# Causal convolution as TensorE products, scans in place, and a new order of products in a state-space mixer with a mixture of experts behind it

## The chip, the cores and the metric

The kernel runs on one core of a Trainium2 chip. The metric is the device time of one execution in microseconds. Everything is float32 in the part that changes.

## The reference, cut to what matters

Two layers with a residual each: a Mamba-like mixer over (2, 2048, 256), then a mixture of 16 experts. Only the mixer changes.

```python
xz = inputs @ W_in                      # 256 -> 2 x 512
x, z = split(xz)
x = silu(causal_depthwise_conv(x, conv_w, 4 taps) + conv_b)
dt_in, Bm, Cm = split(x @ W_x)          # 256, 16, 16
dt = softplus(dt_in @ W_dt + b_dt)
# for each of 16 states s, over time:
#   h[s] = exp(dt * A[:, s]) * h[s] + dt * Bm[s] * x
#   y   += Cm[s] * h[s]
y = (y + x) * silu(z)
out = y @ W_out
```

## The kernel before

The 4096 tokens are cut into 8 chunks of 512 time steps (TC). A chunk has the 512 inner channels as 4 tiles of 128 partitions (IB = 4) and 4 time tiles of 128 (TT = 4). `body` runs `chunk(q)` on each engine for q = -2 to 8, and each chunk has 16 steps, one for each state s. In one step the engines work on chunk q's states (`units`), on the output of chunk q-1 (`post`), on the inputs of chunk q+1 (`pre`), and on the layer norm of chunk q+2 (`ahead`). The order within an engine is written out by hand, and semaphores join the engines.

What happens for state s of chunk q:
- GpSimd, `b_times_du` (L461): `db = du * B[s]`, 128x2048, in a ring of 4 buffers. Then `c_times_h` (L471) for state s-2: the late time tiles of h times C, in place.
- ScalarE, `decay` (L633): `dx = exp(dt * A)`, one 128x512 activation into PSUM for each channel tile, in two buffers, so `decay` i waits for scan i-2. Between the decays it copies finished products out of the two `mm` banks (`evacuate`, lists EVAC_A, EVAC_M, EVAC_B). It also keeps the last column of each state (`keep_carry`).
- VectorE, `scan` (L893): four scans of 128x512 for each state, h from dx and db, in a ring of 3 h buffers. Between them `add_state` (L850) adds C times the turned h to the sum y, one instruction for each time tile. VT = 2 tiles are always added in this way, and in the 8 states of SPLIT a third.
- TensorE, `turn_state` (L724): transposes those time tiles of h into the two hT banks. `sum_state` (L742): adds the remaining tiles, already multiplied by C on GpSimd, into `acc`. The rest of its work is products (`product`, lists MID and END), each into one of two banks by BANK. A product waits until the one before in its bank is evacuated.

In `product` xi0 to xi3 are the x half of `W_in` for the next chunk, z0 to z3 the z half, bc, dti and dt the products with `W_x` and `W_dt`, uT, yT, xnT and xhT transposes, out the product with `W_out`, rt the router.

The convolution before: ScalarE copies an xi product into `conv` with the last tap as its scale (L658), and VectorE adds the three other taps with `tap` (L884), 12 instructions for each chunk between the scans of states 3 to 6. The last tap frees the bank. `keep_spill` on GpSimd (L493 to L498) carries the three columns of overlap to the next chunk. In state 7 ScalarE loads another table, makes `u = silu(conv)` and `zg = silu(zg)`, and loads the first table again. `softplus_exp` and `softplus_log` (L616, L622), the dt and du products on GpSimd (L443, L452) and then the first db follow. At the start, chunk q = -1 does this preparation with no states to hide it.

Of the kernel before, what the change touches and what calls it, by code (L numbers as in the profile page):

```python
# [25 lines left out]
P = 128  # L26
# [5 lines left out]
def mixer_moe(nc, x, w_in, conv_w, conv_b, w_x, w_dt, b_dt, a_log, w_out,  # L32
# [30 lines left out]
    with ExitStack() as ctx:  # L63
# [52 lines left out]
        conv_begun = sem("conv_begun")  # L116
        taps_added = sem("taps_added")
        spilled = sem("spilled")
# [35 lines left out]
        SPLIT = (7, 8, 9, 10, 11, 12, 13, 14)  # L154
# [13 lines left out]
        def added(q, s, t):  # L168
# [12 lines left out]
        EVAC_A = [[], ["uT0", "uT1"], [], ["xi0"],  # L181
                  ["xi1"], ["xi2"], ["xi3"], [],
                  ["z0", "bc"], [], ["ct"], ["dt1"],
                  ["dt3"], ["z1"], ["rt1"], []]
        EVAC_B = [[], [], ["yT2", "yT3"], ["out0"],
                  ["out1"], ["out2"], ["out3"], [],
                  ["dti0"], ["dti1"], ["dt0"], ["dt2"],
                  ["xhT1"], ["z2"], ["z3"], ["xnT0", "xnT1"]]
        BANK = dict(uT0=0, uT1=1, yT0=0, yT1=1, yT2=0, yT3=1, xi0=0, out0=1, xi1=1, out1=0, xi2=0, out2=1, xi3=1,
                    out3=0, z0=0, bc=1, dti0=0, dti1=1, ct=0, dt0=1, dt1=0, dt2=1, dt3=0, xhT0=1, xhT1=0, z1=1,  # L190
                    rt0=0, z2=1, rt1=0, z3=1, xnT0=0, xnT1=1)
        EVAC_M = [["yT0", "yT1"] if s == 2 else ["xhT0"] if s == 12 else ["rt0"] if s == 13 else [] for s in range(NS)]
# [49 lines left out]

        def ring(q, s):

            return (q * NS + s) % 3

        NDB = 4

        def ahead_ring(q, s):

            return (q * NS + s) % NDB
# [18 lines left out]
        with ExitStack() as part1:  # L270
# [27 lines left out]
            dt_log = conv  # L298
            dt = [sb1(f"dt{k}", [P, IB, TC]) for k in range(2)]
# [4 lines left out]
            db = [sb1(f"db{k}", [P, IB, TC]) for k in range(NDB)]  # L304
            h = [sb1(f"h{k}", [P, IB, TC]) for k in range(3)]
# [18 lines left out]
            with nc.Block() as block:  # L324
# [73 lines left out]
                def _(pool):  # L398
# [4 lines left out]
                    pool.memset(conv[:, :, TC:], 0.0).then_inc(carry_zeroed, 1)  # L403
# [4 lines left out]
                    pool.wait_ge(carry_zeroed, 4)  # L408
# [3 lines left out]
                    def chunk(q):  # L412
# [6 lines left out]
                        for s in range(NS):  # L419
# [6 lines left out]
                            if pre and s == 7:  # L426
                                keep_spill(q, nxt)
# [6 lines left out]
                            if ahead and s == 13:  # L434
# [10 lines left out]
                            if ahead and s == 14:  # L445
                                newton(nt_in, mv_in, guess_in, c * 2 + 2, norm_in, c * 7 + 1)
# [8 lines left out]
                    def b_times_du(q, par, s):  # L455
# [4 lines left out]
                        wait(pool, scan_done, scans(q, s - NDB))  # L460
                        pool.tensor_tensor(db[ahead_ring(q, s)][:], du[par][:],  # L461
# [26 lines left out]
                    def keep_spill(q, nxt):  # L488

                        a = q + 1  # L490
                        for k in range(IB):
                            evacuated(pool, q, f"xi{k}")
                        pool.tensor_tensor(conv[:, :, 0:SPILL], conv[:, :, 0:SPILL], spill[nxt][:], ALU.add  # L493
                                           ).then_inc(spilled, 1)
                        pool.wait_ge(spilled, a * 3 + 1)
                        pool.tensor_scalar(spill[nxt][:], conv[:, :, TC:], 1.0, None, ALU.mult).then_inc(spilled, 1)
                        pool.wait_ge(spilled, a * 3 + 2)
                        pool.memset(conv[:, :, TC:], 0.0).then_inc(spilled, 1)  # L498

# [11 lines left out]
                def _(act):  # L511
# [11 lines left out]
                    act.wait_ge(a_ready, 2)  # L523

                    def chunk(q):
# [7 lines left out]
                        for s in range(NS):  # L533
# [12 lines left out]
                            if s == 7 and (pre or units):  # L546

                                act.preload_act_table_set(SILU_SET)
                                if pre:
                                    act.wait_ge(spilled, (a + 1) * 3)  # L550
                                    act.activation(u[:], conv[:, :, 0:TC], ACT.Silu).then_inc(u_ready, 1)  # L551
                                if units:
                                    evacuated(act, q - 1, "z0")
                                    evacuated(act, q - 1, "z3")
                                    act.activation(zg[par][:], zg[par][:], ACT.Silu).then_inc(zg_ready, 1)
# [7 lines left out]
                            if post and s == 10:  # L563
                                act.wait_ge(norm_mid, p * 7 + 7)
                                act.wait_ge(xhat_stored, q * 16)
                                for t in range(TT):
                                    act.activation(xhat[:, t, :], x1[:, t, :], ACT.Identity,
                                                   scale=nt_mid[:, 6, t:t + 1], bias=nt_mid[:, 7, t:t + 1]
                                                   ).then_inc(xhat_ready, 1)
                            if pre and s == 11:  # L570
                                softplus_exp(q, a, 0)
                            if pre and s == 12:
                                softplus_exp(q, a, 1)
                            if ahead and s == 13:
# [12 lines left out]
                            if units:  # L587
                                decay(q, par, s, 2)
                            for name in wanted(EVAC_M[s], q):
                                evacuate(q, name)  # L590
                            if units:
                                decay(q, par, s, 3)

                            for name in wanted(EVAC_B[s], q):
                                evacuate(q, name)
                            if pre and s == 11:
                                softplus_log(a, 0)
                            if pre and s == 12:
                                softplus_log(a, 1)
                            if ahead and s == 14:  # L600
                                normalise_in(c, (2, 3))
# [998 lines left out]
```

## Time and profile before

| | before |
|---|---|
| median of 3 runs | 1340.11 us (1339.73 to 1340.16) |
| the profiled execution | 1340.03 us, of which the span is 1338.3 us |
| busy of the span: VectorE | 1158.6 us, 87% |
| GpSimd | 1048.4 us, 78% |
| TensorE, matmuls | 970.0 us, 72% |
| ScalarE | 779.4 us, 58% |
| mean granted TensorE clock | 0.879 of full speed |

Three stretches are to be told apart: the preparation up to the first scan at 71.6 us, the mixer's eight chunks from there to about 1060 us, and the routing and the experts behind. Shares over the whole span mix them, so the rows below are of windows and of single stretches.

### The profile page before, as it was taken

What the parts mean: (1) busy time and instruction counts of PE and PEld (TensorE: products, weight loads), DVE (VectorE), ACT (ScalarE), POOL (GpSimd) and SP (SyncE); (2) the same over time, 40 slices, a digit from 0 to 9 for tenths busy, and PEclk for the clock granted to TensorE, in tenths of its full rate; (3) what the DMA queues carried; (4) which work ended last, traced back from release to release, by engine and by line L of the source; (5) the groups of instructions that cost most, each with busy time, mean ns of one, the idle gap of its engine ahead of it and who ended that gap; (6) DMA issues with size and microseconds to landing.
All of it is one profiled execution on the core that took longest, in us unless ns stands there. A gap on an engine that the chain in (4) does not pass through costs nothing. (4 is left out here: it accounts for less than half of the span.)

```text
span 1338.3 us, 15727 instructions
## 1 busy us (share of the span) xinstructions
PE 970.0 (72%) x5193; PEld 675.1 (50%) x5193; DVE 1158.6 (87%) x1518; ACT 779.4 (58%) x1372; POOL 1048.4 (78%) x580
## 2 busy tenths in 40 slices
PE   4856868776876777687758777776756525899996
PEld 1333446445543644464445446444644413689995
DVE  3088899999999999999999999999999188799995
ACT  3545655685577567556855775675564210588884
POOL 1398799889898988997898989899996000578884
PEclk9978978997999799889979997998867756999998
DMA  3111212221122212122221221132121060477762
GB/s 116 49 60 48 61 53 74 72 84 64 59 66 80 75 48 90 56 75 67 90 64 60 65 79 58 47 91 69 59 75 49 32 251 0 157 234 242 244 180 33
DMA packets 72901, 116.30 MB, mean 87 GB/s; under 512 B 11722, under 2 KB 50292, under 8 KB 68596
## 3 DMA queue, kind: packets, MB, share of 16 engines
q1 hardware_dynamic: 65396, 106.38, 24.2%
q0 software_dynamic: 7168, 8.66, 3.5%
q8 instruction: 41, 0.67, 0.2%
q10 hardware_dynamic: 256, 0.26, 0.1%
q14 instruction: 40, 0.33, 0.1%
HBM read 101.64 MB, written 13.37 MB: 86 GB/s over the span
## 5 line engine op out<-in xcount | busy, mean ns | idle before, releaser
L893 DVE TENSOR_TENSOR_SCAN h<-dx,carry,db 128x512 f32<-128x512 f32 x512 | 637.3, 1270 | 82.1 <-POOL db L461 43.0
L461 POOL TENSOR_TENSOR db<-du,bb 128x2048 f32<-128x2048 f32 x128 | 580.0, 4532 | 1.6
L633 ACT ACTIVATE dx<-dt,a_sb 128x512 f32<-128x512 f32 x512 | 346.7, 688 | 272.2 <-DVE h L893 271.6
L724 PE MATMUL hT<-ident,h 128*128 128x128 f32 x1280 | 222.5, 314 | 249.1 <-DVE h L893 140.6
L724 PEld LDWEIGHTS hT<-ident,h 128*128 128x128 f32 x1280 | 161.4, 158 | 339.0 <-DVE h L893 192.9
L471 POOL TENSOR_TENSOR h<-h,cc 128x1024 f32<-128x1024 f32 (+1 forms) x128 | 232.6, 1817 | 25.5 <-ACT carry L627 25.4
L850 DVE SCALAR_TENSOR_TENSOR y<-hT,c_tok,y 128x512 f32<-128x512 f32 x296 | 214.5, 727 | 0.0
L742 PE MATMUL acc<-ident,h 128*128 128x128 f32 x768 | 121.1, 301 | 3.3 <-POOL h L471 3.3
L742 PEld LDWEIGHTS acc<-ident,h 128*128 128x128 f32 x768 | 105.3, 159 | 31.0 <-issue 23.3
L817 PE MATMUL mm<-u,w_x_sb 128*128 128x512 f32 (+1 forms) x192 | 99.6, 670 | 15.8 <-ACT u L551 15.8
L1390 POOL DMA_INDIRECT xe<-xhat_dram,idx_all x32 | 41.9, 1311 | 84.2 <-POOLq L1076 69.8
L884 DVE SCALAR_TENSOR_TENSOR conv<-mm,vecs,conv 128x512 f32<-128x512 f32 x96 | 70.7, 738 | 12.5 <-ACT conv L658 12.3
L1524 DVE TENSOR_TENSOR w_lo<-raw,w_hi 128x1024 bf16<-128x1024 f32 x64 | 76.6, 1220 | 2.1 <-ACT w_hi L1436 1.2
L1407 POOL DMA_INDIRECT out_dram<-ye,idx_all x32 | 59.9, 1870 | 21.0 <-issue 12.5
L817 PE MATMUL mm<-w_in_sb,xnT 128*128 128x512 f32 x128 | 69.2, 667 | 5.8 <-ACT zg L678 3.5
L1466 PE MATMUL hb<-xeT_hi,w_hi 128*128 128x256 bf16 x256 | 69.8, 273 | 1.5 <-DVE xeT_lo L1518 1.5
L1466 PE MATMUL yb<-w_hi,hid_lo 128*128 128x256 bf16 x256 | 69.8, 273 | 0.0
L1466 PE MATMUL yb<-w_lo,hid_hi 128*128 128x256 bf16 x256 | 69.8, 273 | 0.0
L1466 PE MATMUL hb<-xeT_lo,w_hi 128*128 128x256 bf16 x256 | 69.8, 273 | 0.0
L1466 PE MATMUL yb<-w_hi,hid_hi 128*128 128x256 bf16 x256 | 69.8, 273 | 0.0
L1466 PE MATMUL hb<-xeT_hi,w_lo 128*128 128x256 bf16 x256 | 69.8, 273 | 0.0
L1448 ACT ACTIVATE hid<-hb,b_cols 128x256 f32<-128x256 f32 x128 | 52.8, 463 | 27.4 <-PE hb L1466 27.4
(203 smaller groups left out, 1573.9 us busy)
## 6 DMA issues: line engine op xcount, KB each, us to landing
bb<-b_scratch SPq DMA_DIRECT2D x128, 256.0 KB, 3.4
raw<-in_L_ffn_fc_weight_dram SPq DMA_DIRECT2D x32, 1024.0 KB, 6.3
cc<-b_scratch SPq DMA_DIRECT2D x128, 128.0 KB, 2.9
x_in<-in_L_attn_inputs_dram SPq DMA_DIRECT2D x8, 512.0 KB, 4.7
x_res<-in_L_attn_inputs_dram SPq DMA_DIRECT2D x8, 512.0 KB, 4.8
out_dram<-x_res SPq DMA_DIRECT2D x8, 512.0 KB, 4.0
xhat_dram<-xhat SPq DMA_DIRECT2D x8, 512.0 KB, 4.0
b_all<-in_L_ffn_fc_bias_dram SPq DMA_DIRECT2D x1, 2048.0 KB, 20.6
```

The lines of the kernel that those rows point to most:

```text
L461: pool.tensor_tensor(db[ahead_ring(q, s)][:], du[par][:], bb[s % NBB][:].unsqueeze(1).broadcast_to([P, IB, TC]), ALU.mult).then_inc(db_rea ...
L471: pool.tensor_tensor(late, late, cc[s % NCC][:, (first - VT) * P:].unsqueeze(1).broadcast_to([P, IB, (TT - first) * P]), ALU.mult).then_in ...
L633: act.activation(dx[i % 2][:], dt[par][:, i, :], ACT.Exp, scale=a_sb[:, i, s:s + 1]).then_inc(da_ready, 1)
L724: last = pe.transpose(hT[(n - 1) % 2][:, i * P:(i + 1) * P], h[ring(q, s)][:, i, t * P:(t + 1) * P], ident[:])
L742: last = pe.matmul(acc[t - VT][:, i * P:(i + 1) * P], h[ring(q, s)][:, i, t * P:(t + 1) * P], ident[:], start=False, stop=s == NS - 1, is_ ...
L817: last = pe.matmul(dst, lhsT(j), rhs(j), start=(j == 0), stop=(j == n - 1))
L850: dve.scalar_tensor_tensor(out=dst, in0=bank[:], scalar=scalar, in1=y[:, t, :], op0=ALU.mult, op1=ALU.add).then_inc(y_added, 1)
L884: done = dve.scalar_tensor_tensor(out=conv[:, tile, begin:begin + TC], in0=bank[:], scalar=vecs[:, j * IB + tile:j * IB + tile + 1], in1=c ...
L893: dve.tensor_tensor_scan(h[ring(q, s)][:, i, :], dx[i % 2][:], db[ahead_ring(q, s)][:, i, :], carry[:, par, s, i:i + 1], ALU.mult, ALU.add ...
L1407: pool.indirect_dma_start(out=out_flat, out_offset=bass.IndirectOffsetOnAxis(ap=column(e, half), axis=0), in_=ye[e % 2][half][:], in_offse ...
L1466: last = pe.matmul(out, a(x), b(y), start=start and i == 0, stop=stop and i == 2)
L1524: dve.tensor_tensor(piece(w_lo[e % 2], n), piece(raw[e % 3], n), piece(w_hi[e % 2], n), ALU.subtract).then_inc(lo_first if e == 0 else lo_ ...
```

## The change

- The convolution becomes products. VectorE makes 16 diagonal matrices `tap_diag` once, at the very start, ahead of its first layer norm. The product cv of a channel tile is four matmuls of 128x512 with shifted slices of `conv` (TensorE), which ScalarE copies into `u` with the bias. `tap` and `keep_spill` are gone. Two small ScalarE copies (a halo of three columns in, `keep_tail` out) stand in for the overlap, and silu works on `u` in place.
- The scan works in place: GpSimd writes db into the h buffer, and the two rings (4 db, 3 h) become one of 6. The scan no longer waits for buffers; `b_times_du` waits until TensorE has turned and summed the state six before.
- SPLIT has ten states (5 to 14), not eight (7 to 14). VectorE takes the third tile of two more states, and GpSimd and TensorE's `acc` take it in two fewer.
- `turn_state` is cut in two. Tiles 0 and 1 are turned ahead of the MID products, the third tile behind them.
- MID, END, EVAC_A, EVAC_M, EVAC_B and BANK are new. `moments_in` moves from state 12 to state 7, the softplus and the norm steps move by a state or so.

```diff
-        SPLIT = (7, 8, 9, 10, 11, 12, 13, 14)
+        SPLIT = (5, 6, 7, 8, 9, 10, 11, 12, 13, 14)
...
-        MID = [["uT0", "uT1"], [], ["yT0", "yT1", "yT2", "yT3"], ["out0"],
-               ["out1"], ["out2"], ["out3"], [],
-               ["dti0"], ["dti1"], ["dt0"], ["dt2"],
-               ["xhT0", "xhT1"], ["rt0", "z2"], ["z3"], ["xnT0", "xnT1"]]
-        END = [[], [], ["xi0"], ["xi1"],
-               ["xi2"], ["xi3"], ["z0"], ["bc"],
-               [], ["ct"], ["dt1"], ["dt3"],
-               ["z1"], ["rt1"], [], []]
+        MID = [["uT0", "uT1"], [], ["yT0", "yT1"], ["cv0"],
+               ["cv1"], ["cv2"], ["cv3"], [],
+               ["dti1"], ["dt0"], ["dt2"], ["z0"],
+               ["xhT0", "xhT1"], ["z2"], ["rt1"], ["xnT0", "xnT1"]]
+        END = [["xi0"], ["xi1", "xi2"], ["yT2", "yT3"], ["out0", "xi3"],
+               ["out1"], ["out2"], ["out3"], ["dti0"],
+               ["bc"], ["ct", "dt1"], ["dt3"], ["z1"],
+               [], ["rt0"], ["z3"], []]
+        EVAC_A = [[], ["uT1", "xi0"], ["xi2"], ["yT2", "yT3"],
+                  ["out0", "xi3"], ["out1"], ["out2"], ["out3"],
+                  ["dti0"], ["bc"], ["ct", "dt1"], ["dt3"],
+                  ["z1"], ["xhT0"], ["z2", "rt0"], ["rt1", "z3"]]
+        EVAC_M = [["yT0"] if s == 2 else ["xhT1"] if s == 13 else [] for s in range(NS)]
+        EVAC_B = [["uT0"], ["xi1"], ["yT1"], ["cv0"],
+                  ["cv1"], ["cv2"], ["cv3"], [],
+                  ["dti1"], ["dt0"], ["dt2"], ["z0"],
+                  [], [], [], ["xnT0", "xnT1"]]
+        BANK = dict(uT0=0, uT1=1, xi0=0, xi1=1, xi2=0, yT0=1, yT1=0, yT2=1, yT3=0, cv0=1, out0=0, xi3=1,
+                    cv1=0, out1=1, cv2=0, out2=1, cv3=0, out3=1, dti0=0, dti1=1, bc=0, dt0=1, ct=0, dt1=1,
+                    dt2=0, dt3=1, z0=0, z1=1, xhT0=0, xhT1=1, z2=0, rt0=1, rt1=0, z3=1, xnT0=0, xnT1=1)
...
-        NDB = 4
+        NH = 6
...
+            tap_diag = sb1("tap_diag", [P, TAPS, IB, P])
-            db = [sb1(f"db{k}", [P, IB, TC]) for k in range(NDB)]
-            h = [sb1(f"h{k}", [P, IB, TC]) for k in range(3)]
+            h = [sb1(f"h{k}", [P, IB, TC]) for k in range(NH)]
...
# GpSimd, b_times_du
-                        wait(pool, scan_done, scans(q, s - NDB))
-                        pool.tensor_tensor(db[ahead_ring(q, s)][:], du[par][:],
+                        if q * NS + s >= NH:
+                            earlier, state = divmod(q * NS + s - NH, NS)
+                            pool.wait_ge(ht_ready, added(earlier, state, tiles_added(state) - 1))
+                            pool.wait_ge(sum_done, q * NS + (s - NH + 1))
+                        pool.tensor_tensor(h[ring(q, s)][:], du[par][:],
...
# TensorE, chunk
                             if units and s > 0:
-                                turn_state(q, s - 1)
+                                turn_state(q, s - 1, range(VT))
                             for name in wanted(MID[s], q):
                                 product(q, name)
+                            if units and s > 0:
+                                turn_state(q, s - 1, range(VT, tiles_added(s - 1)))
...
# TensorE, product
+                                "cv": (bank[:], lambda j: tap_diag[:, j, k, :], lambda j: conv[:, k, j:j + TC], TAPS),
...
# ScalarE, evacuate and state 5
+                            act.activation(conv[:, :, 0:SPILL], spill[nxt][:], ACT.Copy).then_inc(halo_loaded, 1)
+                            "xi": (conv[:, k, SPILL:], bank[:], ACT.Copy, {}),
+                            "cv": (u[:, k, :], bank[:], ACT.Identity, {"bias": vecs[:, CONVB + k:CONVB + k + 1]}),
+                        act.activation(spill[nxt][:], conv[:, :, TC:], ACT.Copy).then_inc(tail_kept, 1)
...
# VectorE
+                    for j in range(TAPS):
+                        for i in range(IB):
+                            dve.tensor_scalar(tap_diag[:, j, i, :], ident[:], vecs[:, j * IB + i:j * IB + i + 1], None,
+                                              ALU.mult).then_inc(diag_ready, 1)
...
-                            dve.tensor_tensor_scan(h[ring(q, s)][:, i, :], dx[i % 2][:], db[ahead_ring(q, s)][:, i, :],
+                            dve.tensor_tensor_scan(h[ring(q, s)][:, i, :], dx[i % 2][:], h[ring(q, s)][:, i, :],
...
-                                if ahead and s == 12 and i == 0:
+                                if ahead and s == 7 and i == 1:
                                     moments_in()
-                                if pre and 3 <= s < 7 and i > 0:
-                                    tap(s - 3, i - 1)
```

## Rows read from the trace of the kernel before

**Rows 1.** Timeline of VectorE: start us, us, line, what, count, idle before and releaser.

```profile
71.55 7.16 DVE L893 TENSOR_TENSOR_SCAN h<-dx,carry,db 128x512 f32<-128x512 f32 x6 [38.69 <-POOL db L461]
...
127.02 2.46 DVE L893 TENSOR_TENSOR_SCAN h<-dx,carry,db 128x512 f32<-128x512 f32 x2 [3.66 <-ACT dx L633]
139.39 1.28 DVE L893 TENSOR_TENSOR_SCAN h<-dx,carry,db 128x512 f32<-128x512 f32 x1 [2.60 <-PE hT L724]
...
184.75 1.28 DVE L893 TENSOR_TENSOR_SCAN h<-dx,carry,db 128x512 f32<-128x512 f32 x1 [2.06 <-ACT dx L633]
...
252.05 3.63 DVE L893 TENSOR_TENSOR_SCAN h<-dx,carry,db 128x512 f32<-128x512 f32 x3 [1.28 <-ACT dx L633]
...
866.14 3.63 DVE L893 TENSOR_TENSOR_SCAN h<-dx,carry,db 128x512 f32<-128x512 f32 x3 [1.22 <-ACT dx L633]
```

**Rows 2.** One whole period by windows: busy us of PE, PEld, DVE, ACT, POOL, clock, DMA.

```profile
743.46:866.14 122.68, 91.70 (x430) 59.41 (x429) 116.75 (x137) 77.48 (x137) 112.47 (x54) 0.92 0.21 66
```

**Rows 3.** Timeline of VectorE inside one period.

```profile
461.07 0.73 DVE L850 SCALAR_TENSOR_TENSOR y<-hT,c_tok,y 128x512 f32<-128x512 f32 x1
461.71 0.74 DVE L884 SCALAR_TENSOR_TENSOR conv<-mm,vecs,conv 128x512 f32<-128x512 f32 x1
462.37 1.27 DVE L893 TENSOR_TENSOR_SCAN h<-dx,carry,db 128x512 f32<-128x512 f32 x1
...
547.20 1.28 DVE L893 TENSOR_TENSOR_SCAN h<-dx,carry,db 128x512 f32<-128x512 f32 x1 [1.82 <-ACT dx L633]
```

**Rows 4.** Timeline of TensorE inside the same period.

```profile
460.93 0.60 PE L799 MATMUL mm<-x_res,ident 128*128 128x256 f32 x2
...
463.09 1.04 PE L742 MATMUL acc<-ident,h 128*128 128x128 f32 x8
463.96 1.88 PE L817 MATMUL mm<-xnT,w_in_sb 128*128 128x512 f32 x4
...
502.55 3.60 PE L817 MATMUL mm<-u,w_x_sb 128*128 128x512 f32 x8
505.99 1.04 PE L742 MATMUL acc<-ident,h 128*128 128x128 f32 x8
```

**Rows 5.** TensorE by windows: busy us, granted clock, DMA share, GB/s.

```profile
440.00:455.00 15.00, 7.48 (x34) 0.72 0.33 98
455.00:495.00 40.00, 33.50 (x166) 0.97 0.15 50
```

**Rows 6.** Timeline of ScalarE in state 7.

```profile
490.33 1.28 ACT L548 ACT_TABLE_LOAD   x1
...
497.00 1.30 ACT L633 ACTIVATE dx<-dt,a_sb 128x512 f32<-128x512 f32 x2
```

**Rows 7.** GpSimd by line, 250 to 960 us: busy us, mean ns, idle before.

```profile
L461 POOL TENSOR_TENSOR db<-du,bb 128x2048 f32<-128x2048 f32 x95 | 430.5, 4532 | 1.3
...
L452 POOL TENSOR_TENSOR du<-dt,u 128x1024 f32<-128x1024 f32 x12 | 28.3, 2360 | 0.0
```

**Rows 8.** Timeline of GpSimd around states 6 to 9.

```profile
482.83 2.38 POOL L471 TENSOR_TENSOR h<-h,cc 128x1024 f32<-128x1024 f32 x1
491.22 0.21 POOL L493 TENSOR_TENSOR conv<-conv,spill 128x12 f32<-128x12 f32 x1 [6.01 <-DVE conv L884]
...
503.24 1.26 POOL L471 TENSOR_TENSOR h<-h,cc 128x512 f32<-128x512 f32 x1
```

**Rows 9.** Timeline of the preparation: VectorE, TensorE, ScalarE and GpSimd.

```profile
7.88 1.41 DVE L901 BATCH_NORM_STATS2 st_in<-x_in 128x6 f32<-128x256 f32 x4 [7.88 <-ACT b_cols L517]
...
17.09 5.08 PE L817 MATMUL mm<-xnT,w_in_sb 128*128 128x512 f32 x8 [0.73 <-ACT xnT L678]
...
33.96 12.17 PE L817 MATMUL mm<-u,w_x_sb 128*32 128x512 f32 x24 [3.08 <-ACT u L551]
...
32.00 1.91 ACT L551 ACTIVATE u<-conv 128x2048 f32<-128x2048 f32 x1 [1.98 <-POOL conv L498]
...
67.01 13.44 POOL L461 TENSOR_TENSOR db<-du,bb 128x2048 f32<-128x2048 f32 x3
```

More of the change, by code:

```diff
@@ L185, in mixer_moe @@
[L185 to L191, printed above, removed]
@@ L433, in chunk @@
                                 newton(nt_mid, mv_mid, guess_mid, p * 2 + 2, norm_mid, p * 7 + 1)
-                            if ahead and s == 13:
+                            if ahead and s == 10:
                                 pool.wait_ge(aggr_in, c * TT + TT)
@@ L444, in chunk @@
                                                    ).then_inc(dt_ready, 1)
-                            if ahead and s == 14:
+                            if ahead and s == 12:
                                 newton(nt_in, mv_in, guess_in, c * 2 + 2, norm_in, c * 7 + 1)
@@ L562, in chunk @@
                                                ).then_inc(guess_mid, 1)
[L563 to L574, printed above, removed]
+                            if pre and s == 5:
+                                keep_tail(a, nxt)
+                            if ahead and s == 11:
                                 act.wait_ge(norm_in, c * 7 + 1)
@@ L585, in chunk, with keep_tail, normalise_mid @@
                                 act.dma_start(lt[row_of(p) * E:(row_of(p) + 1) * E, :], logitT[:]).then_inc(logit_stored, 16)
[L587 to L601, printed above, removed]
+                    def keep_tail(a, nxt):
+                        evacuated(act, a - 1, "xi2")
+                        evacuated(act, a - 1, "xi3")
+                        act.wait_ge(halo_loaded, a + 1)
+                        act.activation(spill[nxt][:], conv[:, :, TC:], ACT.Copy).then_inc(tail_kept, 1)
+                    def normalise_mid(q, p, tiles):
+                        act.wait_ge(norm_mid, p * 7 + 7)
+                        act.wait_ge(xhat_stored, q * 16)
+                        for t in tiles:
+                            act.activation(xhat[:, t, :], x1[:, t, :], ACT.Identity,
+                                           scale=nt_mid[:, 6, t:t + 1], bias=nt_mid[:, 7, t:t + 1]
+                                           ).then_inc(xhat_ready, 1)
                     def normalise_in(a, tiles):
@@ L647, in evacuate @@
                             wait(act, dt_ready, a * 2)
+                            wait(act, tail_kept, a)
+                            act.activation(conv[:, :, 0:SPILL], spill[nxt][:], ACT.Copy).then_inc(halo_loaded, 1)
+                        if name == "cv0":
+                            wait(act, du_ready, a * 2)
                         if name == "rt0":
@@ L712, in chunk, with turn_state @@
                                 product(q, name)
-                    def turn_state(q, s):
-                        pe.wait_ge(scan_done, scans(q, s))
-                        for t in range(tiles_added(s)):
+                    def turn_state(q, s, tiles):
+                        for t in tiles:
+                            pe.wait_ge(scan_done, scans(q, s))
                             n = added(q, s, t)
@@ L777, in product @@
                             ready("xhT0", "xhT1")
-                        if name == "bc":
+                        if kind == "cv":
+                            ready(f"xi{k}")
+                            pe.wait_ge(halo_loaded, a + 1)
+                            if q < 0:
+                                pe.wait_ge(diag_ready, TAPS * IB)
+                        if name == "dti0":
                             pe.wait_ge(u_ready, a + 1)
```

91 lines of the change are left out of this document (37 added, 54 removed).

## The prediction, made before the changed kernel was run

> **What bounds the kernel now.** I read the timeline of VectorE first, because its idle times divide the mixer into equal parts. The wait in state 7, for a decay behind the two silus, recurs from 252.05 to 866.14 us, five periods later [rows 1]: 614.1 / 5 = 122.8 us a period. Then the windows, one for each period; the reader is to see that all five look like the one shown [rows 2]. VectorE is busy 116.75 us of it and idle 6.0, GpSimd 112.5, TensorE 92 at a clock of about 0.9, ScalarE 77.5. VectorE sets the pace, GpSimd is 4 us behind it, and 6 us are stalls. Third, the idle times inside a period: VectorE waits for dx alone, nearly never for a turned tile. The longest, 1.82 us [rows 3], comes where ScalarE stands in `evacuate` for a TensorE product. So TensorE, though not the busiest, sets the stalls through ScalarE's strict order. Last, the start: the first scan comes at 71.55 us, and VectorE has waited 38.7 us for db [rows 1]. Nothing hides that chain, so each microsecond added to it counts whole.
>
> **The change, part by part.** Sums are made against the profiled execution's 1340.03 us (span 1338.3 and 1.7 around it), which is the median of the runs within 0.1 us.
>
> *VectorE's work in a period.* From start to start a tap takes 0.66 us and an add 0.64 [rows 3], a scan about 1.19 (three take 3.63, with 0.08 of overlap at each change) [rows 1]. 12 taps go, -7.8; two adds come, +1.3. 116.75 becomes 110.2. `moments_in` only moves. The in-place scan has the same operands by kind (one in PSUM, one in SBUF), and I price it at nothing; its bounds from the nearest row are 0 and 0.05 us on 1.28, 3 us a period, and the low end is taken because only the address changes.
>
> *GpSimd's.* The product with C takes 2.38 us for two tiles and 1.26 for one [rows 8], twice: -2.2. `keep_spill` goes with its three small instructions, -0.6. 112.5 becomes 109.7 [rows 2], and the wait of 6.01 us for the taps goes too [rows 8]. Work of 110 on both engines is the floor of the period.
>
> *TensorE's.* Eight records of 128x512, four float32 products, lie 3.44 us apart (502.55 to 505.99), so 0.43 us a record; a turned tile is half of 0.87 (463.09 to 463.96); an out product is 460.93 to 463.09, 2.16 [rows 4]. One cv is four taps of two records, 8 x 0.43 = 3.44; four of them are 13.8 us. 92 becomes 106 us a period. It still fits, but not everywhere:
>
> - State 3: two tiles turned 0.87, cv0 3.44, sum 0.87, out0 2.16, xi3 1.72: 9.1 us. States 4 and 5: 7.3 each. State 6, with the third tile of 5: 7.8. Together 31.5.
> - VectorE without taps: four scans 4.8 and two adds 1.3, 6.1; in state 6 6.7. Together 25.0.
>
> TensorE turns the next state's tiles only after the list of the step before, and VectorE needs tile 0 2.4 us into a state (1.2 in state 6). Take the start of state 3 as 0. TensorE begins its turning 0.6 early but cv0 waits for yT2's evacuation, so it ends state 3 at 9.05; tile 0 of state 3 is there at 9.7 where VectorE, at state 4 from 6.05, wants it at 8.4. The next ones come at 17.0 (wanted 16.0 by the delayed VectorE, or 17.2, since cv1's evacuation holds the next decay until 14.7) and 24.3 (wanted 23.3). State 7 begins at 29.8, not 24.9: a stall of 4.9 us.
>
> - State 7: out3 ends at 31.5, ScalarE copies it, then the block of loads and silus takes 6.7 us (490.33 to 497.00) [rows 6] and dx is ready at 39.1. VectorE has two scans, three adds and both moments, until 38.9; the stall, with tile 0 late, is 1.2.
> - States 8 and 9: turned 0.87, dti1 3.44, third tile 0.44, sum 0.44, bc 3.44 are 8.6 against VectorE's 6.7. Tile 0 comes at 50.9 and is wanted at 49.4: 1.5.
> - States 12 to 15: du, dt and db on GpSimd. db takes 4.53 and du 2.36 [rows 7]. The first log of softplus now comes in state 12, 3.3 us in, and GpSimd waits for it 1.3 us. dt, db, C, dt, du, db, C, du, db bring the next chunk's first db 1.4 us after VectorE wants it.
> - Other new waits (ring of 6, `keep_tail`, halo, the turned third tile): the ring's wait is on work that TensorE did two states earlier, and behind it on GpSimd are C and the next db. Nothing, unless TensorE lags two states. What hides cv's copies on ScalarE (0.6 each) is its 45 us of idle time.
>
> Stalls 4.9 + 1.2 + 1.5 + 1.4 = 9.0. I add 1.3 for state 1, where xi1 and xi2 stand ahead of the turned tiles and the clock is low: 0.72 in the stretch with state 1 against 0.97 behind it [rows 5], so a product there may take twice as long. By the Trainium skill ("TensorE: Matmul & The Clock Gate", section "What's actually happening") the array's clock is throttled by default and activity releases it, between 1.2 and 2.4 GHz. By that rule the added products would help themselves, and the 1.3 would be nothing; the two windows agree with it, 7.48 of 15 us busy going with 0.72 and 33.5 of 40 with 0.97.
>
> The period: 110.2 + 10.3 = 120.5 against 122.8, rounded -2.4. Six chunks (1 to 6): **-15 us** (bounds: stalls as before, 6.0, -39; stalls of 15, +15).
>
> *Chunk 0* has no output of a chunk before it, so TensorE's state 3 is 6.9 and the next 5.2: no stall there. Work -6.5. Its stalls before, 3.66 + 2.60 + 2.06 = 8.3 [rows 1], become 1.2 + 1.5 + 1.4 + 1 = 5.1. **-10 us** (-14 to -5).
>
> *Chunk 7* prepares nothing: no taps, two adds more. **+1 us**.
>
> *The start.* The 16 diagonals stand ahead of VectorE's first moments at 7.88 us [rows 9]. The nearest rows are four of 128x256 in 1.41 us, 0.35 each; half the size bounds one by 0.1 and 0.2, so 1.6 to 3.3 in all, and I take 2.5. Everything shifts by it. The four xi products and taps took from 17.09 to the silu's start at 32.00, 14.9 us [rows 9]. Now TensorE does four xi (6.9, and 1.7 more for the cold first one: 5.08 for eight records against 3.44) and four cv (13.8), and xi3, cv2 and cv3 each wait 0.85 for the bank of the product before them: 24.9. Then a copy and the table load, 2.1, in series with it. u comes at 19.6 + 24.9 + 2.1 + 1.9 = 48.4, not 33.9: +14.4. Behind u: 12.2 us for dti and bc as before [rows 9], dt0 to dt3 with banks in turn, 8.5, but z0 and z1 are now evacuated ahead of the softplus: 3.4 us, less 0.4 of overlap. The db on GpSimd at 67.01 moves to about 84.4, +17.4 in all. **+17 us** (12 to 21).
>
> Sum: 1340.0 + 17 - 10 - 15 + 1 = **1333 us**.
>
> **The rivals.**
> *VectorE's taps are simply gone.* TensorE gets ahead in states 0 to 2 and the stalls stay at the old 6.0: period 116.2, six times -6.6 is -39; 1340 + 17 - 10 - 39 + 1 = 1309. With stalls of only 2 us it would be 1283. For it: the moved third tile and the moved softplus take away old stalls. Against: 31.5 us of TensorE against 25.0 of VectorE.
> *TensorE's column of cv and out becomes the bound, slower.* If the column of states 3 to 6 runs partly at the lower clock, as the stretch just ahead of it does [rows 5], each microsecond there is paid in full: 4 us more a period, 124.5, and 1340 + 17 - 9 + 10 + 1 = 1359. It decides from a period of 121.4 on, 0.9 us above mine, since the start's 17 us have to be earned back. For it: TensorE's queue is one line, and each late tile delays ScalarE too. Against: the column is dense, and dense stretches had 0.97.
> *The start alone.* If the diagonals cost little and the bank waits overlap, +12 and 1328; with cold products +21 and 1337. That is within my case.
> *Nothing gained.* Floor, GpSimd: it has 109.7 us of work and strict order; if it loses 12 us to waits for ScalarE the period stays 121.5 and the time 1340.
>
> **Chances.** My case, 1324 to 1341: 0.52. Taps simply gone, 1283 to 1324: 0.20. The column or GpSimd worse, 1341 to 1370: 0.28. A measurement of this kernel can tell about 0.2%, 2.7 us, from no change. Faster than that 0.62, within it 0.13, slower 0.25. The range 1308 to 1350 leaves out the far ends of both rivals; my own case's is 1324 to 1341.
>
> **What would show it.** First scan at 86 to 91 us, not 71.55. The silu wait recurring every 120.5 us. VectorE busy 110 us a period; scans still 1.27 us. Idle time ahead of the adds from hT (none before), in states 4, 5, 6 and 9. The mm product from `tap_diag` 16 times a chunk in pairs of records at 0.43. TensorE 105 us busy a period, at a clock of 0.9 or more. GpSimd without its wait for the taps. I am wrong if the adds show no idle time (first rival), if cv records take 0.85 in states 3 to 6 (second), or if the first scan comes before 83 us.

## The result: slower by 0.4%, and where the profile after shows it

The changed kernel takes 1346.24 us (1344.42 to 1346.66, 5 runs) against 1340.11 of before in the same session (1338.58 to 1341.47, 5 runs): ratio 1.0043, 95% interval 1.0032 to 1.0055. Its profiled span is 1344.6 us. The forecast was 1333, so the sign was wrong. The time lies in the wide range of 1308 to 1350, but not in my own case's (1324 to 1341); it lies where the slower rival was put, at 0.28. The two traces, cut at the same instructions (the first scan, and the two gates of tiles 0 and 1 early in each chunk):

| stretch | before | after | change | forecast |
|---|---|---|---|---|
| up to the first scan | 71.55 | 93.22 | +21.7 | +17 |
| first scan to the gates in chunk 1 | 125.91 | 118.33 | -7.6 | -10 |
| five periods, to the gates in chunk 6 | 613.76 | 602.80 | -11.0 | -12 |
| the sixth, to the gates in chunk 7 | 119.17 | 121.57 | +2.4 | -2.4 |
| the last chunk, to its own gates | 104.47 | 104.84 | +0.4 | +1 |
| the rest | 303.44 | 303.84 | +0.4 | 0 |

The changes sum to 6.3, which is 1344.6 - 1338.3. In the steady part the change does nearly what was forecast: 120.56 us a period against 122.75. It isn't enough to pay for the start.

VectorE's timeline of the changed kernel, the first scan and then every idle time of one period:

```profile
93.22 7.16 DVE L894 TENSOR_TENSOR_SCAN h<-dx,carry,h 128x512 f32<-128x512 f32 x6 [67.57 <-POOL h L457]
...
448.68 2.46 DVE L894 TENSOR_TENSOR_SCAN h<-dx,carry,h 128x512 f32<-128x512 f32 x2 [1.45 <-POOL h L457]
...
479.69 0.75 DVE L866 SCALAR_TENSOR_TENSOR y<-hT,c_tok,y 128x512 f32<-128x512 f32 x1 [1.30 <-PE hT L729]
...
484.93 2.46 DVE L894 TENSOR_TENSOR_SCAN h<-dx,carry,h 128x512 f32<-128x512 f32 x2 [1.37 <-ACT dx L634]
...
492.27 1.28 DVE L894 TENSOR_TENSOR_SCAN h<-dx,carry,h 128x512 f32<-128x512 f32 x1 [1.24 <-ACT dx L634]
...
494.37 0.75 DVE L866 SCALAR_TENSOR_TENSOR y<-hT,c_tok,y 128x512 f32<-128x512 f32 x1 [0.81 <-PE hT L729]
...
502.15 0.75 DVE L866 SCALAR_TENSOR_TENSOR y<-hT,c_tok,y 128x512 f32<-128x512 f32 x1 [1.00 <-PE hT L729]
...
509.17 3.63 DVE L894 TENSOR_TENSOR_SCAN h<-dx,carry,h 128x512 f32<-128x512 f32 x3 [0.20 <-ACT dx L634]
...
521.25 0.75 DVE L866 SCALAR_TENSOR_TENSOR y<-hT,c_tok,y 128x512 f32<-128x512 f32 x1 [1.78 <-PE hT L729]
...
568.57 2.46 DVE L894 TENSOR_TENSOR_SCAN h<-dx,carry,h 128x512 f32<-128x512 f32 x2 [1.43 <-POOL h L457]
```

The reader is to see adds that wait for TensorE, in states 4, 6, 7 and 9; before, one add in the whole mixer waited, 0.6 us. 1.30 + 1.37 + 1.24 + 0.81 = 4.7 us in the states of the column, 1.20 around the silus, 1.78 in state 9 and 1.43 behind GpSimd.

The windows of two periods (columns as in [rows 2]):

```profile
205.52:327.08 121.56, 101.16 (x466) 63.67 (x465) 110.66 (x127) 79.41 (x142) 110.01 (x51) 0.95 0.22 71
...
568.57:688.43 119.86, 99.94 (x462) 62.34 (x461) 110.35 (x127) 79.59 (x142) 109.97 (x51) 0.94 0.22 72
```

VectorE 116.75 became 110.4, GpSimd 112.5 became 110.0, TensorE 91.7 became 100, not 106, at a clock of 0.94. Since 13.8 of TensorE's are cv, the products that were there before take some 5 us a period less than they did. TensorE's timeline of state 3, the column at work:

```profile
470.79 3.67 PE L828 MATMUL mm<-conv,tap_diag 128*128 128x512 f32 x8
474.30 1.04 PE L747 MATMUL acc<-ident,h 128*128 128x128 f32 x8
475.17 0.60 PE L809 MATMUL mm<-x_res,ident 128*128 128x256 f32 x2
475.60 1.89 PE L811 MATMUL mm<-w_out_sb,du 128*128 128x256 f32 x8
477.33 1.88 PE L828 MATMUL mm<-xnT,w_in_sb 128*128 128x512 f32 x4
479.05 1.04 PE L729 MATMUL hT<-ident,h 128*128 128x128 f32 x8
```

One starts where the one before it ends. The last line is the turned tile of state 3, for which the add at 479.69 waits.

The start, as TensorE, ScalarE and GpSimd show it (compare [rows 9]):

```profile
20.02 8.44 PE L828 MATMUL mm<-xnT,w_in_sb 128*128 128x512 f32 x12 [0.73 <-ACT xnT L681]
28.30 3.60 PE L828 MATMUL mm<-conv,tap_diag 128*128 128x512 f32 x8
32.67 1.98 PE L828 MATMUL mm<-xnT,w_in_sb 128*128 128x512 f32 x4 [0.78 <-ACT u L681]
34.49 3.60 PE L828 MATMUL mm<-conv,tap_diag 128*128 128x512 f32 x8
38.96 3.67 PE L828 MATMUL mm<-conv,tap_diag 128*128 128x512 f32 x8 [0.87 <-ACT u L681]
43.50 3.67 PE L828 MATMUL mm<-conv,tap_diag 128*128 128x512 f32 x8 [0.87 <-ACT u L681]
51.17 13.51 PE L828 MATMUL mm<-u,w_x_sb 128*128 128x512 f32 x24 [4.00 <-ACT u L537]
64.61 1.98 PE L828 MATMUL mm<-dt_in,w_dt_sb 128*128 128x512 f32 x4
...
49.21 1.91 ACT L537 ACTIVATE u<-u 128x2048 f32<-128x2048 f32 x1
...
88.69 13.44 POOL L457 TENSOR_TENSOR h<-du,bb 128x2048 f32<-128x2048 f32 x3
```

### The profile page after: what moved, and what is told of

Its sections match the earlier page's. It is cut to its first block and busy times, and to the rows that moved or that the text cites. A ratio compares the mean times of both kernels' runs of the same rounds, so it can differ in the third digit from the quotient of the medians.

```text
span 1344.6 us, 16350 instructions
## 1 busy us (share of the span) xinstructions
PE 1050.4 (78%) x5447; PEld 705.7 (52%) x5449; DVE 1110.4 (83%) x1454; ACT 795.7 (59%) x1420; POOL 1028.3 (76%) x555
## 5 line engine op out<-in xcount | busy, mean ns | idle before, releaser
L894 DVE TENSOR_TENSOR_SCAN h<-dx,carry,h 128x512 f32<-128x512 f32 x512 | 635.4, 1270 | 102.3 <-POOL h L457 78.1
L457 POOL TENSOR_TENSOR h<-du,bb 128x2048 f32<-128x2048 f32 x128 | 581.4, 4543 | 1.6
L729 PEld LDWEIGHTS hT<-ident,h 128*128 128x128 f32 x1344 | 168.1, 154 | 268.2 <-DVE h L894 186.7
L467 POOL TENSOR_TENSOR h<-h,cc 128x512 f32<-128x512 f32 (+1 forms) x128 | 216.4, 1691 | 59.0 <-ACT carry L628 58.5
L866 DVE SCALAR_TENSOR_TENSOR y<-hT,c_tok,y 128x512 f32<-128x512 f32 x312 | 227.2, 730 | 35.9 <-PE hT L729 35.9
L828 PE MATMUL mm<-conv,tap_diag 128*128 128x512 f32 x256 | 117.0, 600 | 2.1 <-ACT u L681 1.7
L747 PE MATMUL acc<-ident,h 128*128 128x128 f32 x704 | 107.9, 291 | 2.6 <-POOL h L467 2.6
L747 PEld LDWEIGHTS acc<-ident,h 128*128 128x128 f32 x704 | 90.1, 153 | 16.2 <-issue 11.1
L828 PE MATMUL mm<-xnT,w_in_sb 128*128 128x512 f32 x128 | 72.5, 709 | 20.4 <-ACT y L681 18.9
L1401 POOL DMA_INDIRECT out_dram<-ye,idx_all x32 | 60.2, 1881 | 20.9 <-issue 12.5
L828 PEld LDWEIGHTS mm<-conv,tap_diag 128*128 128x128 f32 x256 | 46.6, 192 | 52.9 <-issue 51.2
```

Source lines behind the costliest of these rows:

```text
L457: pool.tensor_tensor(h[ring(q, s)][:], du[par][:], bb[s % NBB][:].unsqueeze(1).broadcast_to([P, IB, TC]), ALU.mult).then_inc(db_ready, 1)
L467: pool.tensor_tensor(late, late, cc[s % NCC][:, (first - VT) * P:].unsqueeze(1).broadcast_to([P, IB, (TT - first) * P]), ALU.mult).then_in ...
L729: last = pe.transpose(hT[(n - 1) % 2][:, i * P:(i + 1) * P], h[ring(q, s)][:, i, t * P:(t + 1) * P], ident[:])
L747: last = pe.matmul(acc[t - VT][:, i * P:(i + 1) * P], h[ring(q, s)][:, i, t * P:(t + 1) * P], ident[:], start=False, stop=s == NS - 1, is_ ...
L828: last = pe.matmul(dst, lhsT(j), rhs(j), start=(j == 0), stop=(j == n - 1))
L866: dve.scalar_tensor_tensor(out=dst, in0=bank[:], scalar=scalar, in1=y[:, t, :], op0=ALU.mult, op1=ALU.add).then_inc(y_added, 1)
```

## The experiments

The time is a median; the other columns are read from the one profiled execution. "Five" is the mean of the five periods, "sixth" the one after them.

| run | time | first scan | to the gates in chunk 1 | five | sixth |
|---|---|---|---|---|---|
| before | 1340.1 | 71.6 | 125.9 | 122.75 | 119.2 |
| after | 1346.2 | 93.2 | 118.3 | 120.56 | 121.6 |
| e1 diagonals late | 1341.4 | 88.1 | 119.6 | 120.22 | 121.6 |
| e2 order of the start | 1335.4 | 82.8 | 119.4 | 120.22 | 121.6 |
| e3 two taps | 1297.6 | 85.0 | 115.9 | 114.44 | 114.8 |
| e4 eight in SPLIT | 1343.0 | 93.1 | 119.7 | 119.89 | 121.5 |
| e5 ring alone | 1339.0 | 71.8 | 126.1 | 122.37 | 119.3 |
| e6 one tap | 1306.9 | 68.3 | 122.5 | 118.84 | 116.0 |
| e7 xi3 early | 1332.6 | 92.2 | 115.9 | 119.40 | 118.2 |
| e8 bc late | 1335.9 | 88.9 | 116.8 | 119.57 | 118.7 |
| e9 all four | 1314.1 | 80.2 | 114.6 | 117.65 | 118.5 |
| e10 moments late | 1359.5 | 92.4 | 120.8 | 122.90 | 119.9 |
| e11 all four, eight | 1310.9 | 81.6 | 116.0 | 117.57 | 117.0 |

A mean of five hides one thing: in the changed kernel and its variants a period has a short and a long form, 1.4 to 1.7 us apart (the last section shows the two of the changed kernel). The short ones are 119.9 us in after, e1, e2 and e4, 113.8 in e3, 118.2 in e7, 118.7 in e8, 117.0 in e9 and 116.9 in e11. Two of after's five are long, one of e1's and e2's, none of e4's and four of e7's. What an edit does to the period is read from short against short; that an edit changes the number of long ones is not shown by single traces.

**e1, the diagonals behind the first moments.**

```diff
-                    for j in range(TAPS): ...   # ahead of chunk()
                                 if ahead and s == 7 and i == 1:
                                     moments_in()
+                                    if q == -2:
+                                        make_diagonals()
```

> The changed kernel, with the 16 diagonals built behind VectorE's first layer-norm moments instead of ahead of them. Theory A (the start is what makes the change slower, and each piece of it counts whole): the 3.1 us from 7.65 to 10.79 leave the chain, the first scan comes at 90.2 us instead of 93.2, and the time is 1343. Rival B (the loss sits in the steady chunks, and the start has slack elsewhere): the first scan stays near 93 and the time 1346. Both: the period stays 120.6 us.

Ratio to before 1.0009 (0.9999 to 1.0019). The first scan came 5.1 us earlier, not 3.1. Timeline of VectorE and TensorE:

```profile
88.08 7.16 DVE L896 TENSOR_TENSOR_SCAN h<-dx,carry,h 128x512 f32<-128x512 f32 x6 [64.89 <-POOL h L457]
...
17.53 6.92 PE L828 MATMUL mm<-xnT,w_in_sb 128*128 128x512 f32 x12 [0.73 <-ACT xnT L681]
...
47.16 12.38 PE L828 MATMUL mm<-u,w_x_sb 128*128 128x512 f32 x24 [4.00 <-ACT u L537]
```

The same 12 records took 6.92 us and not 8.44, and the same 24 took 12.38 and not 13.51. Over the 24 the granted clock is 0.86 here and 0.79 in the changed kernel. Over the 12 it reads 1.00 in both, so what made these slower than 0.43 us each isn't shown. The xi products begin 2.5 us earlier, at 17.53 and not 20.02, which is the edit's; the shorter records, 1.5 and 1.1 us, are the other 2.6. They need no edit: e3 and e8, whose products up to there are those of the changed kernel, began the 12 records at 20.04 and 19.99 and took 7.54 and 7.07 us. The medians, 4.9 us apart, are nearer to 5.1 than to 2.5, and why stays open. Theory A holds, rival B falls.

**e2, an order of its own for chunk -1.** Banks strictly in turn, z0 behind cv3, z1 behind the softplus.

```diff
+        FIRST_END = [["xi0"], ["xi1", "xi2"], ["xi3"], ["cv0"], ["cv1"], ["cv2"], ["cv3", "z0"], ["dti0"],
+                     ["dti1", "bc"], ["dt0", "dt1"], ["dt2", "dt3"], ["ct"], [], ["z1", "z2"], ["z3"], ["xnT0", "xnT1"]]
...
-                            for name in wanted(END[s], q):
+                            for name in wanted(end_of(q, s), q):
```

> The changed kernel, with an order of its own for the products of the preparation alone (chunk -1): banks in strict turn, z0 in the gap behind cv3, z1 moved behind the softplus; all other chunks as they are. Theory A: the three waits for a bank between cv products (0.87 us each), the wait of 1.05 before dt1 and the 2.5 us in which the softplus stands behind z0 and z1 go, 6 to 7 us in all; first scan at about 86.5 and 1339.5. Rival B: the waits only move to the silu and to GpSimd, first scan above 91, time 1345.

Ratio 0.9962 (0.9948 to 0.9976): with this alone the change is faster than before. Timeline:

```profile
82.81 7.16 DVE L922 TENSOR_TENSOR_SCAN h<-dx,carry,h 128x512 f32<-128x512 f32 x6 [57.08 <-POOL h L485]
...
29.62 13.90 PE L856 MATMUL mm<-conv,tap_diag 128*128 128x512 f32 x32
...
47.52 10.68 PE L856 MATMUL mm<-u,w_x_sb 128*128 128x512 f32 x24 [2.28 <-ACT u L565]
```

The four cv run without a gap, and the first scan comes 10.4 us earlier, not 6.5. The excess is mostly the third line: the 24 records run at a granted clock of 1.00, 10.68 us against 13.51. With z0 in the gap TensorE's wait ahead of them is 2.28 us and not 4.00, but that isn't shown to be the reason, since e11 has the same order and the same wait:

```profile
44.67 12.38 PE L856 MATMUL mm<-u,w_x_sb 128*128 128x512 f32 x24 [2.28 <-ACT u L565]
```

So of the 10.4 us some 7.6 are the new order's, and the 2.8 of the 24 records may be this run's. The median time fell by 10.9. Rival B falls.

**e3, half of the convolution left out on TensorE.**

```diff
-"cv": (bank[:], lambda j: tap_diag[:, j, k, :], lambda j: conv[:, k, j:j + TC], TAPS),
+"cv": (bank[:], lambda j: tap_diag[:, j + 2, k, :], lambda j: conv[:, k, j + 2:j + 2 + TC], TAPS - 2),
```

> The changed kernel with only the last two of the four taps in each cv product (half of the convolution is left out, four records of 0.43 us less for each cv). Theory A (TensorE's column of states 3 to 6, 31.5 us against VectorE's 25, makes the new stall of 4.9 us a period): the column shrinks to 24.6, the idle time ahead of the adds in states 4 to 6 goes, the period falls from 120.6 to about 116, and the start is 6.9 us shorter: 1346 - 7 - 6 x 4.5 = 1312. Rival C (GpSimd with its 110 us of work in strict order sets the period): the period stays within 1 us of 120.6, the idle time moves from the adds to the scans with db as its end, and the time is 1338.

Ratio 0.968 (0.9663 to 0.9696). The time is 1297.6, 14 us below theory A's 1312, for of 6.9 us of records a chunk the period gives back 6.1, more than the 4.5 expected and the column's 4.7. VectorE's idle times of one period:

```profile
424.14 2.46 DVE L894 TENSOR_TENSOR_SCAN h<-dx,carry,h 128x512 f32<-128x512 f32 x2 [1.43 <-POOL h L457]
...
463.92 1.28 DVE L894 TENSOR_TENSOR_SCAN h<-dx,carry,h 128x512 f32<-128x512 f32 x1 [0.46 <-POOL h L457]
...
490.70 0.75 DVE L866 SCALAR_TENSOR_TENSOR y<-hT,c_tok,y 128x512 f32<-128x512 f32 x1 [1.78 <-PE hT L729]
...
537.99 2.46 DVE L894 TENSOR_TENSOR_SCAN h<-dx,carry,h 128x512 f32<-128x512 f32 x2 [1.43 <-POOL h L457]
```

The four waits of the column are gone, and so are those in state 7, which came from out3 being late. What is left is state 9 and GpSimd. Rival C falls at this period: GpSimd with the same work goes along with 113.9 us.

**e4, eight states in SPLIT.** `SPLIT = (7, 8, ... 14)` in the changed kernel.

> The changed kernel with the eight states of before in SPLIT instead of ten: VectorE does two adds fewer a chunk (-1.3 us), GpSimd two products with C longer by 1.1 each (+2.2), TensorE the same. Theory A (VectorE and TensorE's column set the period): the two adds lay behind TensorE's late tiles in states 6 and 7, so the period falls by 0.3 to 1 us, time 1341 to 1345. Rival C (GpSimd sets it): the period rises by 1 to 2 us, time 1353 to 1360, with longer idle time behind db.

Ratio 1.0014 (1.0004 to 1.0023), 3.2 us less than with ten. The adds' idle time over the mixer falls from 35.9 to 25.8 us, but that of the scans behind dx rises from 22.8 to 40.3: what the adds no longer wait the scans do, since it is TensorE that is late. GpSimd's 1.43 stays, so rival C falls again. The time is in theory A's range, but not by its road: the short periods are 119.9 us with eight as with ten, and the profiled execution's gain is that none of its five is long. The third tile of two more states brought nothing here.

**e5, the ring and the in-place scans alone, in the kernel before.**

```diff
-            return (q * NS + s) % 3
+            return (q * NS + s) % 6
...
-pool.tensor_tensor(db[ahead_ring(q, s)][:], du[par][:],
+pool.tensor_tensor(h[ring(q, s)][:], du[par][:],
```

(with the waits as in the change)

> The kernel before with one part alone: the scans in place, in one ring of six buffers, with the new wait on GpSimd in place of the old one on VectorE. Theory A (this part is worth nothing either way): scans 1.27 us as before, period 122.8 us, time 1340 within 2. Rival D (the scan costs more when it reads and writes one buffer, or GpSimd meets its new wait): each 0.05 us on 512 scans is 26 us, time 1350 or more; or idle time appears on GpSimd ahead of the product with B.

Ratio 0.9995 (0.9985 to 1.0004). The scans' row by line:

```profile
L896 DVE TENSOR_TENSOR_SCAN h<-dx,carry,h 128x512 f32<-128x512 f32 x493 | 614.2, 1270 | 42.3 <-ACT dx L636 34.6 <-POOL h L464 6.4
```

1270 ns as before. This part is worth nothing, as forecast.

**e6, the kernel before with one tap on VectorE for each channel tile (two left out).**

```diff
-                            if j == 0:
-                                dve.wait_ge(conv_begun, a * IB + (tile + 1))
-                            else:
-                                dve.wait_ge(taps_added, a * (2 * IB) + (2 * tile + j))
+                            if j < SPILL - 1:
+                                return
+                            dve.wait_ge(conv_begun, a * IB + (tile + 1))
```

> The kernel before with one of VectorE's three taps for each channel tile, not three (two taps of the convolution are left out, eight instructions of 0.66 us a chunk): what VectorE's relief is worth when TensorE is given nothing for it. Theory A: the period falls by nearly all of 5.3 us, to about 118, and the start by 5; 1340 - 7 x 5 - 5 = 1300. Rival C (GpSimd's order holds the period): it falls by 2 us at most, time 1320 or more.

Ratio 0.9741 (0.9722 to 0.976). 5.3 us less on VectorE give 3.9 a period, and the start 3.2, not 5. Between the two theories, nearer to A. A microsecond off VectorE is worth 0.74 here, and in e3 one off cv is worth 6.1 / 6.9 = 0.89. The two don't make an exchange rate for the whole change: 6.5 x 0.74 against 13.8 x 0.89 would be 7.5 us longer a period, and it is 2.2 shorter. The 0.89 is the price of the last 6.9 us of cv, with TensorE's list full; the first 6.9 show no cost, for with two taps the period is 114.4, 8.3 less than before, which is more than the 6.5 that left VectorE (the new order of the rest is in this too).

**e7, xi3 at the end of state 1.**

```diff
-        END = [["xi0"], ["xi1", "xi2"], ["yT2", "yT3"], ["out0", "xi3"],
+        END = [["xi0"], ["xi1", "xi2", "xi3"], ["yT2", "yT3"], ["out0"],
```

(EVAC_A and BANK to match)

> The changed kernel with the product xi3 at the end of state 1, not of state 3. Theory A: TensorE's list of state 3 shrinks from 9.1 to 7.3 us, the first late tile (idle time ahead of the add in state 4, 1.30 us) goes or shrinks to below 0.3, the period falls by 1 to 1.7 us: time 1336 to 1340. Rival E (state 1 is already full at the lower clock): the tiles of state 1 come late in state 2 by as much, period unchanged, 1346.

Ratio 0.9941 (0.9925 to 0.9958), 13.6 us less, and more than theory A's 6 to 10. Short against short the period falls by 1.7, the upper end of what was expected. The mean of five shows only 1.2, since most of them are long; the sixth falls by 3.4, as it was long and is short, and chunk 0's stretch by 2.5. In the period before 561.40 the wait in state 4 is gone, and the next is this, in state 5:

```profile
476.30 2.46 DVE L894 TENSOR_TENSOR_SCAN h<-dx,carry,h 128x512 f32<-128x512 f32 x2 [1.17 <-ACT dx L634]
```

**e8, bc in state 11, z1 in state 8, ct and xhT1 in state 12.**

> The changed kernel with the product bc moved from the end of state 8 to the end of state 11, z1 in its place, ct into state 12 and xhT1 behind it. Theory A: TensorE's list of state 8 falls from 8.6 to 6.9 us, the wait for tile 0 in state 9 (1.8 to 3.0 us) goes, the period falls by 1.5 to 2.5 us; the start changes little: 1331 to 1337. Rival E: the wait comes back in state 12, where bc's 3.44 us are late for the tiles and the softplus: period within 0.5 of 120.6, time 1344 or more.

Ratio 0.9963 (0.995 to 0.9977). The wait in state 9 falls to this:

```profile
510.57 0.75 DVE L866 SCALAR_TENSOR_TENSOR y<-hT,c_tok,y 128x512 f32<-128x512 f32 x1 [0.47 <-PE hT L729]
...
550.37 1.28 DVE L894 TENSOR_TENSOR_SCAN h<-dx,carry,h 128x512 f32<-128x512 f32 x1 [0.83 <-POOL h L457]
```

but the period falls only 1.0 (1.2 short against short): 0.83 comes back as a second wait for GpSimd. Theory A in place, but below its 1.5 to 2.5. The start lost 4.4 us too, since bc no longer stood in its dt chain, which I hadn't counted.

**e9 and e11, the four edits together, with ten and with eight states in SPLIT.**

> The changed kernel with all four repairs: diagonals late, an order of its own for chunk -1, xi3 in state 1, bc in state 11. Theory A (the pieces are in different places, so they add): -10.9 - 13.6 for the measured pieces, -3 to -5 for the diagonals, -9 to -15 for bc, together 1346 - 36 to -44 = 1302 to 1310. Rival G (GpSimd's 110 us of work is the next bound, reached once the period is near 117): 1315 or more, with longer idle time behind db.

> The kernel with all four repairs and eight states in SPLIT. With TensorE's late tiles gone the two adds are either VectorE's time again (theory A: -1.3 us a chunk, up to 10 us faster than with ten) or GpSimd's 2.2 us more are the bound (rival G: as much slower).

e9: ratio 0.9805 (0.9791 to 0.9818). e11: 0.9778 (0.9764 to 0.9792), the fastest here. Windows of e11, two equal stretches:

```profile
405.00:521.00 116.00, 96.02 (x451) 60.61 (x449) 106.45 (x123) 76.58 (x138) 109.58 (x50) 0.95 0.21 66
521.00:637.00 116.00, 100.81 (x460) 63.35 (x460) 107.81 (x125) 78.39 (x142) 111.21 (x51) 0.93 0.23 72
```

GpSimd is busy 110 of 116 us and VectorE 107. The expected 1302 to 1310 was missed by 4 us, and the sum of the pieces as measured by more: 4.9 + 10.9 + 13.6 + 10.3 is 39.7, which gives 1306.5 against 1314.1. That isn't rival G. In the short periods the pieces add to the tenth: 119.9 - 1.7 - 1.2 = 117.0, and 117.0 is e9's. The loss is in the start: alone the four edits brought the first scan forward by 5.1, 10.4, 1.0 and 4.4 us, 20.9 in all, together by 13.0. In chunk -1 e2's order stands in the place of e7's and e8's, so their 1.0 and 4.4 can't come on top, and of e1's 5.1 the 2.6 by which e9 is ahead of e2 came. Ten against eight isn't settled: the medians differ by 3 us, the profiled spans are 1312.0 and 1312.1.

**e10, the layer-norm moments back in state 12.**

```diff
-                                if ahead and s == 7 and i == 1:
+                                if ahead and s == 12 and i == 0:
                                     moments_in()
```

(with GpSimd's and ScalarE's norm steps back in states 13 and 14)

> The changed kernel with the layer-norm moments of the chunk after next back in state 12, and their GpSimd and ScalarE steps in states 13 and 14 as before. Theory A (in state 7 the moments lie inside the wait for the silus, so a chunk that has none of them saves nothing): the wait in state 7 grows from 0.2 to about 2 us, the periods of chunks 1 to 5 rise from 120.6 to 122.4, chunk 6, which has no such moments, stays at 121.6, and the time is 1346 + 6 x 1.8 = 1357. Rival F (they only change place): periods as they were, time 1346.

Ratio 1.0144 (1.0128 to 1.0161). VectorE's wait in state 7:

```profile
513.22 3.63 DVE L894 TENSOR_TENSOR_SCAN h<-dx,carry,h 128x512 f32<-128x512 f32 x3 [1.97 <-ACT dx L634]
```

1.97 instead of 0.20. The five periods rise by 2.3 (short against short by 2.0), the sixth doesn't (it is 1.7 lower, see the last section). The moments' 1.8 us are hidden in state 7 and not in state 12. In the changed kernel's sixth period, which has no such moments, the same 1.97 stands in state 7:

```profile
868.82 3.63 DVE L894 TENSOR_TENSOR_SCAN h<-dx,carry,h 128x512 f32<-128x512 f32 x3 [1.97 <-ACT dx L634]
```

## Why the prediction was wrong, step by step

**What bounds the kernel, and VectorE's and GpSimd's work: right.** 110.2 and 109.7 were forecast, 110.4 and 110.0 measured. The in-place scan costs nothing, which e5 shows alone. TensorE's work was put too high, 106 for 100.

**The column of states 3 to 6: right.** 4.9 us forecast, 4.7 seen, in the places named; e3 shows the cause by taking it away, e7 by moving one product. State 7: 1.2 forecast, 1.00 + 0.20 seen. State 9: 1.5 forecast, 1.8 seen. GpSimd at the boundary: 1.4 forecast, 1.43 seen. The 1.3 us added for state 1 at a low clock isn't in these rows. In the stretch where [rows 5] have 0.72, the changed kernel's clock is 0.89 (452.26 to 467.26), and no wait stands in states 1 and 2. The mean of 120.56 (120.5 forecast) is made of three periods of 119.9 and two of 121.6: the lower clock cost 1.7 us in state 8 of two of them (last section), 0.7 in the mean. So this term was wrong in its place and twice too large, and that the forecast of the period came within 0.1 is in part luck. By the Trainium skill ("TensorE: Matmul & The Clock Gate", section "What's actually happening") activity releases the throttle; the trace agrees, as the mean clock of the five periods went from 0.90 to 0.94 while TensorE's work went from 92 to 101 us.

**The start: too small by 4.7 us.** +17 forecast (12 to 21), +21.7 measured, outside its bounds. The first of the two large misses, in four terms that were each sized too small:
- Diagonals, 2.93 to the first xi and not 2.5.
- From xi to the silu 29.2 us (20.02 to 49.21) and not 27.0. The three waits for a bank, 0.78 and twice 0.87, had been counted at 0.85 each. What hadn't is that the 12 xi records take 8.3 us to the first cv, where 6.9 (5.2, and 1.7 for the cold first one) were in the sum; the rest, 0.8, is lost around the waits.
- From the first record of dti to dt0 13.4 us (51.17 to 64.61), where before's 12.95 (33.96 to 46.91) were taken over: the 24 records took 13.51 at a clock of 0.79, 12.17 before. Like the xi records, these vary from run to run (e1, e3, e8, e11).
- From dt0 to the first db 24.1 us and not 23.1: dt1 waits 1.05 for dt0's two evacuations.

Another 0.4 is +17.4 written as +17.

e2 shows what the bank waits and the z's were worth, 7.6 of the 21.7, and 10.4 with the records that ran faster there. This decides the sign, since with e2 the rest of the change as it is makes 1335 (1334.6 to 1336.0 in five runs).

**The sixth period: the step that failed by its logic.** I multiplied -2.4 by six. The silu waits from which I read 122.8 span five periods only [rows 1], and the sixth was never measured: before it is 119.2, 3.6 below the others' mean. Half of this is that chunk 6 does no moments for a chunk ahead, 1.85 us that counted on VectorE in state 12. The other half is idle time: each of the five has 1.7 to 3 us of waits behind dx or db in its last quarter, and the sixth has none. In the fourth, for example:

```profile
682.70 2.46 DVE L893 TENSOR_TENSOR_SCAN h<-dx,carry,db 128x512 f32<-128x512 f32 x2 [1.42 <-POOL db L461]
```

After, neither is saved. The moments lie inside the wait for the silus, so leaving them out lengthens that wait from 0.20 to 1.97, and the wait for GpSimd at the end, 1.42, stays. "`moments_in` only moves" was the sentence: the move is worth about 2 us in a period that has them (e10) and nothing in the one that hasn't. +2.4 came for -2.4, 4.8 us: 3.6 because before's sixth is shorter than the period I multiplied, and 1.1 because after's, 121.6, is longer than 120.5, being a long one.

**Chunk 0:** -10 forecast, -7.6 measured. VectorE's work fell by 6.3, 6.5 forecast, so it is the stalls. The six idle times that the changed kernel shows there, 1.19, 1.34, 0.96, 1.81, 1.39 and 1.45 us, sum to 8.1, and 5.1 were counted; before's were 9.5, 0.65 and 0.55 more than the 8.3 of the prediction. 1.34 and 0.96 stand in states 4 and 5, in the column of which I wrote "no stall there". The five periods were short by 1, chunk 7 right to 0.6.

The misses add up: 4.7 + 4.8 + 2.4 + 1 + 0.4 for the end - 0.6 = 12.7, of the 13.2 between 1333 and 1346; the rest is -14.4 written as -15 for the six periods. The slower rival wasn't it, though the time fell in its range: its period of 124.5 never came, and the column ran at a granted clock of 1.00 (469.70 to 501.70). The sign came out of terms that occur once, which I priced with less care than the one that occurs five times.

## What to carry to other kernels

- When work moves from the bounding engine to one that has slack, add up the receiving engine's list for each step of the loop, not for the whole loop: 13.8 us fitted into a period and didn't fit into four of sixteen states. One product moved by two states gave 1.7 us in each of six periods (e7).
- A part with nothing beside it, like the first chunk's preparation, needs an order of its own. There banks in turn and other places for two products gave 7 to 10 us that the steady chunks would never show.
- Count the iterations that differ (first, last, last but one) by their own rows before multiplying by the number of chunks.

## What the runs showed of the hardware that I had not expected

The period has two values, 119.9 and 121.6 us, with the same instructions. TensorE's timeline of state 8 in a short period and in a long one:

```profile
511.68 1.09 PE L729 MATMUL hT<-ident,h 128*128 128x128 f32 x8 [2.60 <-DVE h L894]
512.61 3.60 PE L828 MATMUL mm<-u,w_x_sb 128*128 128x512 f32 x8
...
390.08 1.09 PE L729 MATMUL hT<-ident,h 128*128 128x128 f32 x8 [2.60 <-DVE h L894]
391.01 5.29 PE L828 MATMUL mm<-u,w_x_sb 128*128 128x512 f32 x8
```

TensorE waits 2.60 us in both. Behind it dti1 takes 3.60 us in one and 5.29 in the other, and the windows give the clock:

```profile
391.00:401.00 10.00, 10.00 (x29) 0.83 0.28 93
...
512.30:521.00 8.70, 8.70 (x33) 1.00 0.32 106
```

In the long one the granted clock is 0.83 over these 10 us, so part of them is at 1.2 and not at 2.4 GHz; 5.29 - 3.60 is the 1.7 us between the periods. The changed kernel's sixth was a long one, e10's a short one. So part of the sixth period's miss, up to 1.7 us of 4.8, is this and not the moments. But the sixth is long in after, e1, e2 and e4 alike, so it may be more than chance, and what selects the form isn't shown. The same product stream at the start took 10.68 and 12.38 us in e2 and e11, both behind a gap of 2.28, and 12.38 and 13.51 in e1 and after, both behind 4.00. In these traces a wait of TensorE of 2 to 4 us is followed by slow records in some chunks and runs and by none in others, and its length alone doesn't tell which.
